# Two feed-forward layers around a gated attention: reordering the heads of the second layer's attention

## What was changed

In the second layer the context of a head is computed after the projection of the queries and keys two heads on, not directly after the next scores; the output product belongs to the head two back, not one back; the own values are computed ahead of or among the first two heads; head 14 and head 15 are interleaved. VectorE normalises a head before it splits the context of the one before, and the context alternates between banks 6 and 5. The rounding of the weights of queries and keys of head 1 moves behind the linear attention's output, and three products of the last past quad move behind the first projection.

```diff
--- before.py
+++ after.py
@@ -142,9 +142,10 @@
                 where = ("start", 0, n) if n < START else at[piece]
                 plan.setdefault(where, []).append(("att", L, *piece))
             continue
-        for n, piece in enumerate(RING_ORDER[:RING]):
-            plan.setdefault(("moe", 0, 14 + 2 * n // 5), []).append(("att", L, *piece))
-        plan["gap", 0, 0] = [("att", L, *BESIDE_RING)]
+        for n, piece in enumerate(RING_ORDER[:RING - 1]):
+            plan.setdefault(("moe", 0, 14 + n // 2), []).append(("att", L, *piece))
+        plan["gap", 0, 0] = [("att", L, "qk", 1)]
+        plan["gap", 0, 1] = [("att", L, *BESIDE_RING)]
         for n, step in enumerate(LATE_STEPS):
             if step:
                 plan["att", L, n - 1] = [("att", L, *piece) for piece in step]
@@ -278,9 +279,10 @@
         def logits(t, L): return bank[2 + QUERY_TILES[L].index(t)][:, WIDTHS[0]:WIDTHS[0] + E]
         turned = bank[4]
         v_bank = bank[5][:, 0:256]
-        def quad_bank(q, t): return bank[6 if t == 0 and q % 2 else 5]
+        def quad_bank(q, t): return bank[6 if (q, t) in ((1, 0), (3, 0), (1, OWN)) else 5]
         def quad(t, q): return (V_past, V_own)[t][:, 4 * HD * q:4 * HD * q + 4 * HD]
         ctx_bank = bank[6][:, 0:S]
+        def own_ctx_bank(g): return bank[6 - g % 2][:, 0:P]
         ao_bank = bank[7]
         def gating_bank(L): return bank[7 - L]
         def down_bank(t): return bank[6 + t][:, 0:D]
@@ -647,23 +649,28 @@
                     qk_high(0)
                     v_quad(3, 0)
                     v_quad(0, OWN)
+                    v_quad(1, OWN)
+                    exponentials(0)
                     round_weights("att", L, -1)
                     qk_high(1)
-                    exponentials(0)
+                    v_quad(2, OWN)
+                    probsT_high(0)
+                    exponentials(1)
+                    round_weights("att", L, 0)
                     qk_high(2)
-                    exponentials(1)
                     qk_high(3)
-                    for j in range(1, H + 1):
+                    round_weights("att", L, 1)
+                    v_quad(3, OWN)
+                    for j in range(2, H - 2):
                         probsT_high(j - 1)
-                        if 2 <= j < H:
-                            exponentials(j)
-                        if 2 <= j < H - 2:
-                            qk_high(j + 2)
-                        if j < QUADS:
-                            v_quad(j, OWN)
-                        if j == 1:
-                            round_weights("att", L, 0)
+                        exponentials(j)
+                        qk_high(j + 2)
                         round_weights("att", L, j)
+                    probsT_high(H - 3)
+                    for j in (H - 2, H - 1):
+                        exponentials(j)
+                    for j in (H - 2, H - 1):
+                        probsT_high(j)
                     return
                 v_high(0, 0)
                 qk_high(0)
@@ -785,11 +792,12 @@
                     gla_terms_high(1)
                     hT_high(3, 0)
                     gla_output_high(1)
+                    round_weights("gap", 0, 0)
                     v_quad(0, 0)
                     v_quad(1, 0)
                     hT_high(3, 1)
                     v_quad(2, 0)
-                    round_weights("gap", 0, 0)
+                    round_weights("gap", 0, 1)
 
 
         @block.vector
@@ -913,8 +921,9 @@
                     a = S * (g % 2)
                     if L == 1:
                         dve.wait_ge(ctx_done, g + 1)
-                        link(v.tensor_scalar(Ch[:, a:a + P], ctx_bank[:, 0:P], 1.0, None, ALU.mult))
-                        v.tensor_tensor(Cl[:, a:a + P], ctx_bank[:, 0:P], Ch[:, a:a + P].bitcast(F32), ALU.subtract)\
+                        dve.wait_ge(wo_done, g - 1)
+                        link(v.tensor_scalar(Ch[:, a:a + P], own_ctx_bank(g), 1.0, None, ALU.mult))
+                        v.tensor_tensor(Cl[:, a:a + P], own_ctx_bank(g), Ch[:, a:a + P].bitcast(F32), ALU.subtract)\
                             .then_inc(ctx_ready, 1)
                         return
                     dve.wait_ge(ctx_hi, g + 1)
@@ -925,24 +934,29 @@
 
                 if L == 1:
                     qk_low(0)
-                    qk_low(1)
                     masked_scores(0)
                     normalise(0)
-                    qk_low(2)
+                    qk_low(1)
                     masked_scores(1)
                     normalise(1)
+                    context_low(0)
+                    qk_low(2)
                     qk_low(3)
-                    context_low(0)
-                    for j in range(2, H + 1):
-                        if j < H:
-                            masked_scores(j)
+                    for j in range(2, H - 2):
+                        masked_scores(j)
+                        if j > 2:
+                            qk_low(j + 1)
+                        normalise(j)
                         context_low(j - 1)
-                        if j < H:
-                            normalise(j)
-                        if j + 2 < H:
-                            qk_low(j + 2)
                         if j == 3:
                             residual(OWN)
+                    masked_scores(H - 2)
+                    qk_low(H - 1)
+                    masked_scores(H - 1)
+                    normalise(H - 2)
+                    normalise(H - 1)
+                    for j in (H - 3, H - 2, H - 1):
+                        context_low(j)
                     return
                 v_low(0, 0)
                 qk_low(0)
@@ -1300,7 +1314,7 @@
 
                 low = wait_hT_high(3, t)
                 parts = [weights("att", 1, "v4", DC * q + c) for c in range(DC)]
-                pe.wait_ge(v_hi, quad_made(q, t) - (q == 0 if t else q > 0))
+                pe.wait_ge(v_hi, quad_made(q, t) - ((q, t) != (QUADS - 1, OWN)))
                 for n in these:
                     kind, c = divmod(n, DC)
                     if kind == 2:
@@ -1392,12 +1406,12 @@
                     g = H * L + j
                     p = j // 2
                     pe.wait_ge(pt_hi, g + 1)
-                    after(pe, ctx_ready, g)
+                    after(pe, ctx_ready, g - L)
                     if L == 1:
                         q, a = divmod(j, 4)
-                        pe.wait_ge(v_hi, quad_made(q, OWN) + 1)
+                        pe.wait_ge(v_hi, quad_made(QUADS - 1 if j % 2 else q, OWN) + 1)
                         for t in range(TILES):
-                            last = nc.tensor.matmul(ctx_bank[:, 0:P], quad(t, q)[:, HD * a:HD * a + HD],
+                            last = nc.tensor.matmul(own_ctx_bank(g), quad(t, q)[:, HD * a:HD * a + HD],
                                                     PT32[:, S * (g % 2) + P * t:S * (g % 2) + P * t + P],
                                                     start=t == 0, stop=t == TILES - 1)
                         last.then_inc(ctx_done, 1)
@@ -1429,32 +1443,37 @@
 
                 if L == 1:
                     project_qk(0)
-                    values(QUADS - 1, 0, range(2 * DC, 3 * DC))
+                    values(QUADS - 1, 0, range(1, 3 * DC))
                     values(0, OWN)
+                    values(1, OWN)
+                    scores(0)
                     project_qk(1)
-                    scores(0)
+                    values(2, OWN)
+                    transpose_probs(0)
+                    scores(1)
                     project_qk(2)
-                    scores(1)
+                    context(0)
                     project_qk(3)
-                    transpose_probs(0)
-                    values(1, OWN)
-                    context(0)
-                    for j in range(2, H):
+                    values(3, OWN)
+                    for j in range(2, H - 2):
                         transpose_probs(j - 1)
                         scores(j)
-                        if j == 2:
-                            project_out(0)
+                        project_qk(j + 2)
                         context(j - 1)
-                        if j + 2 < H:
-                            project_qk(j + 2)
-                        if j < QUADS:
-                            values(j, OWN)
-                        project_out(j - 1)
-                    keep_warm(2, bank[2])
+                        project_out(j - 2)
+                    transpose_probs(H - 3)
+                    scores(H - 2)
+                    scores(H - 1)
+                    context(H - 3)
+                    project_out(H - 4)
+                    keep_warm(3, bank[0])
+                    transpose_probs(H - 2)
+                    keep_warm(2, bank[0])
                     transpose_probs(H - 1)
-                    keep_warm(2, bank[2])
+                    context(H - 2)
+                    project_out(H - 3)
```

(4 more changed lines are left out.)

## The program it belongs to

```python
def _L0_ffn_ref(x, ln1_w, ln2_w, wq, wk, wv, wo, gate_w, eg_w, eu_w, ed_w, sg_w, su_w, sd_w):
    h = rmsnorm(x, ln1_w)                      # S, D = 256, 256; H, HD = 16, 128
    q = (h @ wq).reshape(b, s, H, HD)
    k = (h @ wk).reshape(b, s, H, HD)
    v = (h @ wv).reshape(b, s, H, HD)
    scores = jnp.einsum('bqhd,bkhd->bhqk', q, k) / np.sqrt(HD)
    scores = jnp.where(causal, scores, -1e9)
    attn = jax.nn.softmax(scores, axis=-1)
    ao = jnp.einsum('bhqk,bkhd->bqhd', attn, v).reshape(b, s, H * HD) @ wo
    x = x + ao
    ...                                        # router, 16 experts (top 6), shared expert
x = x + 0.5 * _L0_ffn_ref(_layernorm(x), ...)
x = x + _L0_attn_ref(_layernorm(x), W_qkv, W_out)
x = x + 0.5 * _L0_ffn_ref(_layernorm(x), ...)
```

## The kernel as it stood

| | us |
|---|---|
| median of 3 runs (265.11 to 265.42) | 265.41 |
| the profiled execution's own time | 265.27 |
| its span on the slowest core (core 5; all cores 262.0 to 263.4) | 263.4 |
| busy in the span: TensorE / VectorE / ScalarE / GpSimd | 249.9 / 172.3 / 154.9 / 169.7 |
| granted TensorE clock, mean of core 5 | 1.000 |

### Profiler output for the unedited kernel

One profiled execution on the slowest core, in us unless ns is written; L12 is line 12 of the kernel. 1 busy time (PEld: TensorE's weight loads), 2 busy tenths in 40 slices (PEclk: granted clock), 3 DMA queues, 4 the chain that ended last, 5 costly groups with the idle time before them and its releaser, 6 DMA issues.

```text
span 263.4 us, 5286 instructions; the slowest of 8 cores (262.0 to 263.4 us)
## 1 busy us (share of the span) xinstructions
PE 249.9 (95%) x1764; PEld 224.5 (85%) x1764; DVE 172.3 (65%) x593; ACT 154.9 (59%) x385; POOL 169.7 (64%) x145
## 2 busy tenths in 40 slices
PE   8999999999998999999999999998988888899995
PEld 3689999999996799999998966796877776499994
DVE  2678887878886785555598978444555555467553
ACT  2578687878764488665457642565455554174551
POOL 0949899999945379999428940346566663068550
PEclk9999999999999999999999999999999999999999
DMA  7955568656436045786514730032244234005000
GB/s 148 293 172 160 166 181 206 198 161 171 126 116 182 0 122 157 194 215 217 180 40 119 180 102 1 7 109 88 81 119 121 69 120 173 0 15 168 0 2 20
DMA packets 15722, 32.28 MB, mean 123 GB/s; under 512 B 1744, under 2 KB 2384, under 8 KB 15696
## 3 DMA queue, kind: packets, MB, share of 16 engines
q1 hardware_dynamic: 15552, 31.74, 42.5%
q10 hardware_dynamic: 144, 0.20, 0.2%
HBM read 31.80 MB, written 0.13 MB: 121 GB/s over the span
## 4 chain that ended last, share of the span: by engine, by line
PE 78%; ACT 7%; DVE 6%; POOL 3%; issue 3%; DMA 2%; DVEq 0%; ACTq 0%; POOLq 0%
PE bank L1232 45%; PE bank L1424 6%; PE bank L1400 4%; PE bank L1309 4%; PE bank L1375 4%; ACT ring_h L594 3%; PE bank L1516 3%; PE bank L1272 3%; PE bank L1249 3%; PE bank L1386 2%; DMA front<-x_dram 2%; POOL ring_l L495 1%; PE bank L1539 1%; PE bank L1243 1%; ACT PT L638 1%
## 5 line engine op out<-in xcount | busy, mean ns | idle before, releaser
L495 POOL TENSOR_TENSOR ring_l<-raw,ring_h 128x512 fp32r<-128x512 f32 (+1 forms) x81 | 113.2, 1415 | 41.9 <-ACT ring_h L594 40.8
L594 ACT ACTIVATE ring_h<-raw 128x512 fp32r<-128x512 f32 (+1 forms) x71 | 47.5, 688 | 5.2 <-DMA raw<-att_dram 5.0
L626 ACT ACTIVATE bank<-bank,nmax 128x256 f32<-128x256 f32 (+1 forms) x48 | 19.7, 410 | 20.4 <-DVE nmax L883 20.3
L1000 DVE SCALAR_TENSOR_TENSOR work<-work,bank 128x192 f32<-128x192 f32 (+2 forms) x54 | 15.7, 332 | 23.5 <-ACT work L703 23.5
L495 POOL TENSOR_TENSOR kept_l<-raw,kept_h 128x768 fp32r<-128x768 f32 (+3 forms) x18 | 29.5, 1646 | 0.7
L1232 PE MATMUL bank<-kept_h,hT 128*128 128x384 f32 (+3 forms) x144 | 28.2, 317 | 0.0
L617 ACT ACTIVATE QK<-bank 128x512 fp32r<-128x512 f32 (+1 forms) x32 | 17.4, 544 | 17.7 <-PE bank L1232 16.7
L1232 PE MATMUL bank<-hT,ring_h 128*128 128x256 f32 x184 | 26.8, 282 | 0.0
L1232 PE MATMUL bank<-ring_h,hT 128*128 128x384 f32 (+1 forms) x136 | 25.8, 310 | 0.0
L1232 PEld LDWEIGHTS bank<-hT,ring_h 128*128 128x128 f32 x184 | 24.0, 189 | 0.0
L1232 PEld LDWEIGHTS bank<-kept_h,hT 128*128 128x128 f32 x144 | 23.5, 188 | 0.0
(11 more groups left out here) (179 smaller groups left out, 593.8 us busy)
## 6 DMA issues: line engine op xcount, KB each, us to landing
raw<-att_dram SPq DMA_DIRECT2D x68, 256.0 KB, 3.3
raw<-gu_dram SPq DMA_DIRECT2D x18, 384.0 KB, 3.4
raw<-dn_dram SPq DMA_DIRECT2D x10, 384.0 KB, 3.4
raw<-gu_dram SPq DMA_DIRECT2D x4, 256.0 KB, 3.3
raw<-dn_dram SPq DMA_DIRECT2D x2, 256.0 KB, 3.6
raw<-gu_dram SPq DMA_DIRECT2D x1, 368.0 KB, 4.3
raw<-gu_dram SPq DMA_DIRECT2D x1, 352.0 KB, 4.5
front<-front_dram ACTq DMA_DIRECT2D x1, 194.0 KB, 4.3
```

The costliest lines, as they stand in the source:

```text
L495: nc.gpsimd.tensor_tensor(lo, raw_place(n), hi.bitcast(F32), ALU.subtract)\
L594: nc.scalar.activation(place(piece)[0], raw_place(n), ACT.Copy).then_inc(act_rounded, 1)
L626: last = nc.scalar.activation(score_bank(g)[:, a:b], score_bank(g)[:, a:b], ACT.Exp, bias=nmax[:, q:q + 1], scale=-1.0, accum_out=rsum[:, ...
L1000: made = [wrote(v.scalar_tensor_tensor(tanh_t[u % 2][:, o], tanh_t[u % 2][:, o], 1.0, gate_bank(u)[:, o], ALU.add, ALU.mult)) for o in halves]
```

## A guess before measuring

TensorE was taken to bound the kernel where the change acts. Terms: 3.9 + 1.0 - 0.3 - 0.3 = 4.3 us gained, so 261.1 us, 8 times in 10 between 260.0 and 262.9.

## On the chip

Run time went down by 2.2%.

| | before | after |
|---|---|---|
| median of the runs, us | 265.30 (265.11 to 265.42) | 259.36 (259.11 to 259.69) |
| ratio after / before, 95% interval | | 0.9777 (0.9761 to 0.9794) |
| span of the profiled execution, slowest core, us | 263.4 | 257.4 |
| granted TensorE clock | 1.000 | 0.999 |

The kernel became 5.9 us faster.

The account below looks back on a forecast made before the run.

Parts of the forecast that it names:

- Main cause: Late second-layer heads: the context waits for ScalarE's copy of the probabilities; a projection, about 1.2 us, in between covers it.
- The failing step: Context's wait in late second-layer heads: 0.36 us in a head, 4.0 us over the stage, entered as 3.9 us gained.
- The strongest rival in the forecast: Loop scores, masking, exponentials, normalising limits heads at 3.26 us; other losses exceed the tail's gain: 266.0 us; slower 0.02.
- normalising first: VectorE normalises before splitting the context, giving back the about 0.35 us by which the next transposes need the probabilities sooner.
- The last heads: Last three heads: 1.0 us gained of 1.8 us output-product waits; second overlapped head's scores wait 0.9 us for query correction.
- the own values in front: Start of the stage: the order of the own values costs nothing in work; no gain was entered for it.
- The 0.3 us set aside for the first projection: First projection starts about 0.7 us sooner after the last transposed normalised tile, may wait for its low part: 0.3 us lost.
- 0.3 us aside for new short waits: First heads: 0.3 us lost to new short waits.

## Review

### Why the prediction was too cautious

**Main cause, forecast and shown.** It was forecast that TensorE stands in every head because the context follows the scores at once, before ScalarE has copied the transposed probabilities, and that a projection in between covers the copy. That is the mechanism. The new loop over the heads alone (TensorE's and VectorE's order together), with everything else left, brought 260.4 us where the kernel before took 265.0, 4.6 of the 5.9 us; a middle head fell from 3.26 to 2.77 us, and the context's listed wait of 4.1 us is gone.

**The failing step: its size.** The forecast took this wait from the idle column of the matmuls, 0.36 us in a head and 4.0 us in all, less a little: 3.9 us. That column starts counting at the modelled end of the instruction before. Scores have a record of 0.60 us, but the next instruction can start 0.25 us after theirs; the context started 0.95 us after. So the wait was about 0.70 us in a head, twice the listed one. The row of the context's weight load had it all along: 0.76 us in a middle head, 10.1 us over the stage. Of the 0.70 us, 0.22 came back elsewhere in the head and 0.48 stayed. With only ScalarE's rounding moved behind the copy, the wait listed at the matmuls disappeared and a head still took 2.94 us, the context starting 0.64 us after the scores. From head 4 to head 13 the change gained 4.08 us, where the matmul rows of these nine heads had listed 2.9 us, in eight of them; the other 1.1 us of the forecast's 4.0 lay in the heads before. The Trainium skill says the same of the ends in "Perfetto Trace Analysis", section "Tensor Engine Instruction (MATMUL, LD_WEIGHTS)": the profiler estimates a matmul's end from its size and an SBUF delay, so that "the TE profile time is a model, not a measurement". The trace agrees: 0.60 us of record against 0.25 us to the next start.

**The rival that came, at another length.** The strongest rival in the forecast was that the loop from scores through masking, exponentials and normalising would become the limit, with heads left at 3.26 us. It did become the limit of the middle heads, but at 2.77 us: VectorE no longer splits a context between exponentials and normalising, so the reciprocal starts 0.60 us after the exponentials and not 1.08, 0.48 us sooner, which is what a head gained. Three things show it. In every middle head the transposes start 0.06 us after the probabilities are written. Where VectorE's masking of one head was held up 0.95 us, by VectorE's residual in head 3, the head took 3.72 us and not 2.77, 0.95 us more. And with the new loop alone the last heads, which have no projection to compute, still took 2.77 and 2.76 us. So the forecast was right that normalising first gives back what the tighter loop needs; it did not work out how long that loop would be. By the starts, TensorE's own work in a head is about 2.64 us, only 0.13 less (the transposes start 0.20 us after the last product, 0.12 where they don't wait, and the scores 0.27 us after them, not 0.22).

**The last heads.** The forecast gave them 1.0 us, with 0.9 us lost because the scores of head 15 need VectorE's correction of its queries, which stands behind the masking of head 14. That wait is there (0.73 us listed; by starts, 1.33 us from scores to scores where 0.25 would do, about 1.1 us), the output products' waits fell from 1.8 to 0.2 us, and the stretch gained 1.54 us. With the last two heads in turn in the changed kernel it was 1.45 us longer, and the kernel took 260.6 us: the transposes of heads 14 and 15 then waited 0.80 and 0.35 us for their normalised probabilities, 2.77 us apart. The forecast had seen the interleaving as a cost with few benefits; its merit is that two heads share one such chain.

**The first heads.** The forecast had the own values in front as free and worth nothing. Without them the new loop reaches the projection of head 4 1.45 us before its weights are split. With them, and with the interference of the next point removed, head 4 was reached 1.28 us sooner. The 0.3 us set aside for the first projection is about right in size: the product ahead of it starts 0.41 us before it where 0.23 would do, and its first four products take 0.56 us, not 0.46. But it waits for the high part of the normalised tile, from ScalarE (0.45 us listed at its weight load), not for the low part, as forecast.

**Missed on the other side.** The forecast set 0.3 us aside for new short waits and didn't look at what the moved rounding sets beside what. GpSimd's subtraction for the weights of head 1 now falls on VectorE's instruction that makes Z, the normalised tile at the start of the stage, which takes 1.35 instead of 0.41 us; in head 3, VectorE's residual (Y), now between the split of the context and the next masking, meets another such subtraction and takes 1.45 us, so that masking starts 0.95 us late. TensorE's listed waits are 1.16 us (before 0.22) and 0.88 us (before 0). With both instructions where GpSimd is idle they take 0.41 and 0.40 us, and the kernel takes 257.9 us, 1.2 us less by the ratios to the kernel before (0.9730 against 0.9777) and 1.8 us less between the marks of the stage (0.93 on the way to Z, 0.91 in the first heads).

**The sum.** Gains: 4.08 in the middle heads, 1.54 in the last ones, 2.2 in the first ones (1.21 by the marks, and the 0.95 us delay that hides in them); losses: 0.93 on the way to Z and that 0.95. That makes 5.9 us. Forecast were 4.9 and 0.6: both sides too small, and the gains by more.

### What to carry to other kernels

Where TensorE waits behind a matmul, take the wait from the distance between two starts and compare it with the same pair somewhere it doesn't wait; the idle column of the matmuls gave half of it here, and the row of the weight load nearly all of it (0.76 us against 0.70). Put independent matmuls between an instruction and the one that needs another engine's answer to it, and where the independent work runs out, interleave two chains. Then add up the loop through the other engines from start to start: here it is 2.77 us, as long as the head, and so the next thing to shorten. When a rounding or a copy is moved, look at what runs on VectorE at the same moment as GpSimd: a short instruction on the path can grow threefold.

### What the runs showed of the hardware

A VectorE TENSOR_SCALAR of 128x256 float32 from SBUF to SBUF takes 0.41 us alone and 1.35 and 1.45 us where its record begins within 0.07 us of that of a GpSimd TENSOR_TENSOR of 128x512 (1.27 and 1.28 us); both times it ends 0.15 us after the GpSimd one (167.04 against 166.89, and 188.58 against 188.43). That looks like waiting for it rather than sharing with it. The Trainium skill, "SBUF — State Buffer", section "SBUF: two separate sides", describes this: VectorE, in a mode that uses a second port, and GpSimd take a shared pair of ports as "an exclusive lock, not a bandwidth split", and the one that comes later waits for the whole instruction. The order of the ends in the trace agrees; but 0.15 us is less than the 0.41 us that the instruction takes alone, so it isn't shown that all of it waited for the end of the other. The records' starts don't settle who came first: Y's begins 0.02 us before GpSimd's, and it is still Y that is long. Not every VectorE instruction grows: the second half of a context's split, which reads a bank, took 0.29 us from 190.65 us, beside a GpSimd subtraction from 190.68.

The same matmuls cost 0.22 us more in a head in the new order. By the starts, 0.13 us of this are the transposes that wait for the normalised probabilities (0.20 us after the last product, not 0.12) and start the scores later (0.27, not 0.22). The other 0.09 us is the projection behind scores (1.36, not 1.25), the first product behind a context (0.20, not 0.12) and the context behind a projection (0.37, not 0.47). No run isolated why.
